# Block-sparse attention: the last batch's denominators inverted in PSUM, the other batches blended on GpSimd

## The edit

For the last batch the denominators stay on the chip: TensorE multiplies `sums` with the selecting matrix's other half, which puts each denominator on the 8 rows of its head in PSUM (`divide`), and VectorE inverts them there, 128x512 at a time, and multiplies by the gates, which are loaded spread. The compressed part is scaled ahead by GpSimd (`rest`), and the blend is shared by GpSimd and VectorE. Half 0 is handled inside the last two groups' steps. For batches 0 to 2 the way through DRAM stays, but all four blending operations go from VectorE to GpSimd, some pieces come later, and the projection takes a single bank instead of a score slot. ScalarE no longer issues transfers of the last denominators, and 12 filling matmuls (`warm`) stand where 16 and 20 stood.

```diff
-            if at == GROUPS - 1:
+            if b == B - 1 and at >= 2:
+                ends = {(2, 0): [("gates_in", 0), ("rest_in", 0)], (2, 3): [("rest", 0), ("rest_in", 1)],
+                        (2, 6): [("rest", 1), ("gates_in", 1)],
+                        (3, 2): [("divide", 0, 0)], (3, 4): [("divide", 0, 1)], (3, 5): [("numerators", 0), ("blend", 0)],
+                        (3, 6): [("divide", 1, 0)]}
+                for what, *half in ends.get((at, n), ()):
+                    yield what, b, *half
+            elif at == GROUPS - 1:
                 ends = {4: [("gates_in", 0)], 5: [("numerators", 0), ("below", 0)], 6: [("under", 0)]}
...
-                        3: [("under", 1)], 4: [("spread", 0)], 6: [("scale", 0), ("invert", 1), ("keep", 1)],
-                        7: [("blend", 0)]}
+                        3: [("under", 1)], 4: [("spread", 0)], 6: [("invert", 1), ("keep", 1)],
+                        7: [("scale", 0), ("blend", 0)]}
...
-                ends = {0: [("project", 0), ("spread", 1)], 2: [("scale", 1)], 3: [("blend", 1)], 4: [("project", 1)]}
+                ends = {1: [("spread", 1)], 2: [("project", 0)], 4: [("scale", 1), ("blend", 1)], 7: [("project", 1)]}
...
             last = B - 1
-            yield "invert", last, 0
-            yield "keep", last, 0
+            yield "project", last, 0
             yield ("weigh", *pending)
             yield ("sum", *pending)
-            yield "gates_in", last, 1
-            yield "spread", last, 0
+            yield "divide", last, 1, 1
             yield "numerators", last, 1
-            yield "below", last, 1
-            yield "warm", 16, last
-            yield "under", last, 1
-            yield "scale", last, 0
-            yield "blend", last, 0
-            yield "project", last, 0
-            yield "warm", 20, last
-            yield "invert", last, 1
-            yield "keep", last, 1
-            yield "spread", last, 1
-            yield "scale", last, 1
             yield "blend", last, 1
+            yield "warm", 12, last
             yield "project", last, 1
...
-                 "numerators": (key_ring, "act", 2), "project": (score_ring, "dve", 1)}
+                 "numerators": (key_ring, "act", 2), "divide": (score_ring, "dve", 1),
+                 "project": (key_ring, "dve", 1)}
...
+                def rest(b, half):
+                    there = compressed[:, b, columns(half)]
+                    pool.wait_ge(*rest_in.at(16 * 2 * (half + 1)))
+                    settle(pool.tensor_tensor(there, there, factor[:, 0, :], ALU.mult))
+                    pool.tensor_tensor(there, there, factor[:, 1, :], ALU.mult).then_inc(*rest_made.one())
+
+                def blend(b, half):
+                    no, first = HALVES * b + half, numerators[:, half, 0, :]
+                    pool.wait_ge(*key_act.at(one("numerators", b, half).over))
+                    if b == B - 1:
+                        pool.wait_ge(*rest_made.at(half + 1))
+                        pool.wait_ge(*divided.at(half + 1))
+                        settle(pool.tensor_tensor(first, first, last_gates[half][0], ALU.mult))
+                        pool.tensor_tensor(first, first, compressed[:, b, columns(half)], ALU.add).then_inc(*blended.one())
+                        return
+                    if b:
+                        pool.wait_ge(*key_full.at(one("project", b - 1, half).n))
+                    pool.tensor_tensor(factor[:, 1, :], numerators[:, half, 0, :], factor[:, 1, :], ALU.mult)
+                    settle(pool.tensor_tensor(factor[:, 2, :], numerators[:, half, 1, :], factor[:, 2, :], ALU.mult))
+                    settle(pool.tensor_tensor(factor[:, 1, :], factor[:, 1, :], factor[:, 2, :], ALU.add))
+                    pool.tensor_tensor(mixed[:, half, :], factor[:, 1, :], factor[:, 0, :],
+                                       ALU.add).then_inc(*mixed_made.one())
...
+                def divide(b, half, kind):
+                    use = one("divide", b, half, kind)
+                    pe.wait_ge(*key_act.at(one("weigh", GROUPS * (b + 1) - 1, half, kind).over))
+                    if kind == 0:
+                        wait_empty(pe, use, score_empty)
+                    for quad in range(GROUPS):
+                        made = pe.matmul(use.slot[32 * quad:32 * (quad + 1), kind, :], select[:, 1, :],
+                                         sums[:, kind, quad, columns(half)], start=True, stop=True)
+                    made.then_inc(*(score_full if kind else scaled).one())
...
+                def divide(b, half, kind):
+                    use, gate = one("divide", b, half, kind), last_gates[half][kind]
+                    below = use.slot[:, kind, :]
+                    dve.wait_ge(*(score_full.at(use.n) if kind else scaled.at(half + 1)))
+                    settle(dve.reciprocal(below, below))
+                    dve.wait_ge(*last_gates_in[half].at(16 * 2))
+                    dve.tensor_tensor(gate, below, gate, ALU.mult).then_inc(*(score_dve if kind else divided).one())
+
                 def blend(b, half):
-                    no = HALVES * b + half
-                    dve.wait_ge(*factor_in.at(16 * 3 * (no + 1)))
+                    if b < B - 1:
+                        return
+                    first, second = numerators[:, half, 0, :], numerators[:, half, 1, :]
                     dve.wait_ge(*key_act.at(one("numerators", b, half).over))
-                    if b:
-                        dve.wait_ge(*score_full.at(one("project", b - 1, half).n))
-                    dve.tensor_tensor(factor[:, 1, :], numerators[:, half, 0, :], factor[:, 1, :], ALU.mult)
-                    settle(dve.tensor_tensor(factor[:, 2, :], numerators[:, half, 1, :], factor[:, 2, :], ALU.mult))
-                    settle(dve.tensor_tensor(mixed[:, half, :], factor[:, 1, :], factor[:, 2, :], ALU.add))
-                    dve.wait_ge(*blended.at(no + 1))
-                    dve.tensor_tensor(mixed[:, half, :], mixed[:, half, :], factor[:, 0, :],
-                                      ALU.add).then_inc(*mixed_made.one())
+                    dve.wait_ge(*score_dve.at(one("divide", b, half, 1).over))
+                    settle(dve.tensor_tensor(second, second, last_gates[half][1], ALU.mult))
+                    dve.wait_ge(*key_full.at(one("project", b - 1, half).n))
+                    dve.wait_ge(*blended.at(half + 1))
+                    dve.tensor_tensor(mixed[:, half, :], first, second, ALU.add).then_inc(*mixed_made.one())
```

More of the change, by code:

```diff
@@ L1984, in sparse_stage @@
         block_inverse_rows = factor[:, 0:HALVES, :]
+        last_gates = [[mean_rows[:, 0, :], mean_rows[:, 1, :]], [mean_rows_v[:], factor[:, 2, :]]]
         numerators = q_value[:].rearrange("p h (a q) -> p h a q", a=2)
@@ L1992, in sparse_stage @@
          scored, ranked, picked_out, chosen_in, table_in, peaks_made, weighed,
-         below_out, last_below_out, inverted, factor_out, factor_in, blended, mixed_made, step, pool_step) = net.signals(
+         below_out, rest_in, rest_made, divided, scaled, inverted, factor_out, factor_in, blended, mixed_made, step, pool_step) = net.signals(
             "early_loads loads begun key_full key_act key_dve score_full score_dve halved means_made gates_out biased "
@@ L1996, in sparse_stage @@
             "scored ranked picked_out chosen_in table_in peaks_made weighed "
-            "below_out last_below_out inverted factor_out factor_in blended mixed_made step pool_step")
+            "below_out rest_in rest_made divided scaled inverted factor_out factor_in blended mixed_made step pool_step")
         (gather_in,) = net.signals("gather_in", unused=True)
@@ L2001, in sparse_stage @@
         under_in = net.signals("under_in0 under_in1")
+        last_gates_in = net.signals("last_gates_in0 last_gates_in1")
         stack_in = net.signals("stack_in0 stack_in1")
@@ L2265, in sparse_stage @@
                 key_ring.add(ps[:, 7, :])
-            if piece[0] in takes:
+            if piece[0] == "divide" and piece[3]:
+                uses[piece] = uses["divide", *piece[1:3], 0]
+            elif piece[0] in takes:
                 ring, by, count = takes[piece[0]]
@@ L2352, in below @@
                 def below(b, half):
-                    if b == B - 1 and half:
-                        return
                     sp.wait_ge(*key_act.at(one("weigh", GROUPS * (b + 1) - 1, half, 1).over))
@@ L2360, in below, with last_gates_in_, rest_in_ @@
                                          sums[at:at + 1, kind, :, columns(half)]).then_inc(*below_out.dma())
+                def last_gates_in_(half):
+                    if half:
+                        sp.wait_ge(*rest_made.at(2))
+                    else:
+                        sp.wait_ge(*key_full.at(one("block_power", B - 1, 1, GROUPS - 1).n))
+                        sp.wait_ge(*gates_out.at(16))
+                    for k in range(2):
```

(46 more changed lines are left out.)

## The program it belongs to

```python
def _L1_attn_a_ref(hidden_states, Wq, bq, Wk, bk, Wv, bv, Wg, bg, Wo, bo):
    ...
    gates = jax.nn.sigmoid(hidden_states @ Wg + bg)
    ck = k.reshape(B, nh, nblocks, BLOCK, hd).mean(axis=3)
    cv = v.reshape(B, nh, nblocks, BLOCK, hd).mean(axis=3)
    compressed_out = _attn(q, ck, cv)
    ...
    selected_out = _attn(q, sel_k, sel_v)
    ...
    sliding_out = _attn(q, k, v, mask=wmask[None, None])
    g = gates[:, None]
    out = g[..., 0:1] * compressed_out + g[..., 1:2] * selected_out + g[..., 2:3] * sliding_out
    out = out.transpose(0, 2, 1, 3).reshape(B, L, H)
    return out @ Wo + bo
...
    x = x + _L1_attn_a_ref(_layernorm(x, axis=-1), ...)
```

## Where the time went without the edit

| | |
|---|---|
| time, median of 3 runs | 3876.97 us (3868.96 to 3891.06) |
| the profiled execution | 3863.82 us, span 3862.0 us |
| TensorE matmul, busy | 3192.9 us (83%) |
| VectorE, busy | 2807.8 us (73%) |
| ScalarE, busy | 2308.1 us (60%) |
| GpSimd, busy | 1239.8 us (32%) |

### Profiler output for the unedited kernel

The page is one execution under the profiler, slowest core; times in us unless marked ns, Lnnn a source line. Parts: engine busy times, 40 slices in busy tenths (PEclk is TensorE's granted clock), DMA queues, the critical chain, the costliest instruction groups (busy, mean ns, idle before and its releaser), DMA issues. The chain is left out here.

```text
span 3862.0 us, 92355 instructions
## 1 busy us (share of the span) xinstructions
PE 3192.9 (83%) x38480; PEld 1472.6 (38%) x38480; DVE 2807.8 (73%) x4293; ACT 2308.1 (60%) x3868; POOL 1239.8 (32%) x1018
## 2 busy tenths in 40 slices
PE   6999999899867777689979888887995676876799
PEld 2222222256511121156633233333543564654445
DVE  8898899587779999977755677756445667657643
ACT  3888888766554555356643377775645555543565
POOL 1101100045537786735534010001005665552100
PEclk7999999999967788799989899988996666656799
DMA  4101010100010010010036112201000000000000
GB/s 104 29 9 29 14 24 8 33 6 2 11 33 17 17 28 22 17 34 2 2 61 95 18 27 38 39 23 50 1 10 3 4 4 4 4 3 3 31 9 15
DMA packets 136037, 84.90 MB, mean 22 GB/s; under 512 B 92386, under 2 KB 107283, under 8 KB 135491
## 3 DMA queue, kind: packets, MB, share of 16 engines
q1 hardware_dynamic: 132870, 74.71, 9.0%
q0 software_dynamic: 2688, 4.20, 0.7%
q10 hardware_dynamic: 64, 0.07, 0.0%
HBM read 47.23 MB, written 18.33 MB: 17 GB/s over the span
## 5 line engine op out<-in xcount | busy, mean ns | idle before, releaser
L997 DVE TENSOR_REDUCE attn_peak_halves<-attn_ps 128x2 f32<-128x1024 f32 x512 | 601.6, 1219 | 55.2 <-PE attn_ps L828 47.6
L950 ACT ACTIVATE attn_weights<-attn_ps 128x512 f32<-128x512 f32 x1024 | 531.1, 601 | 97.9 <-PE attn_ps L856 97.8
L1258 POOL TENSOR_TENSOR moe_hidden<-moe_exact,moe_hidden 128x512 f16<-128x512 f32 x256 | 297.2, 1165 | 331.7 <-ACT moe_hidden L1242 323.3
L3707 POOL TENSOR_TENSOR delta_q<-delta_q,delta_weighted 128x512 f32<-128x512 f32 x240 | 325.2, 1382 | 236.5 <-ACT delta_weighted L4101 236.2
L254 PE MATMUL moe_ps<-moe_xT_halves,moe_w_halves 128*128 128x512 f16 x1536 | 364.0, 384 | 9.2 <-DVE moe_w_halves L1275 5.9
L3005 DVE TENSOR_REDUCE sparse_peak<-sparse_ps 128x4 f32<-128x1024 f32 x256 | 299.3, 1219 | 93.9 <-PE sparse_ps L2632 93.9
L1793 POOL TENSOR_TENSOR mamba_out_c<-mamba_states,mamba_c_rep 128x1024 f32<-128x1024 f32 x128 | 301.7, 2369 | 169.7 <-DVE mamba_states L1860 132.1
L856 PE MATMUL attn_ps<-attn_q_stack,attn_k_stack 50*128 50x512 f16 x1024 | 321.3, 385 | 27.5 <-ACT attn_weights L950 7.1
L254 PE MATMUL ffn_ps<-ffn_layers,ffn_h_halves 128*128 128x512 f16 x1536 | 334.4, 379 | 3.6 <-ACT ffn_gate L3250 3.6
L1579 PE MATMUL mamba_ps<-mamba_stack,mamba_spread 96*128 96x512 bf16 x512 | 196.7, 489 | 136.5 <-DVE mamba_states L1860 74.2
L1860 DVE TENSOR_TENSOR_SCAN mamba_states<-mamba_decays,mamba_ps 128x1024 f32<-128x1024 f32 x128 | 292.7, 2287 | 16.9
(11 more groups left out here) (454 smaller groups left out, 6328.7 us busy)
## 6 DMA issues: line engine op xcount, KB each, us to landing
mamba_stack<-mamba_parts SPq DMA_DIRECT2D x96, 128.0 KB, 2.4
sparse_factor<-sp_factor SPq DMA_DIRECT2D x24, 256.0 KB
sp_halves<-sparse_parts SPq DMA_DIRECT2D x8, 512.0 KB, 3.0
ffn_h<-in_h SPq DMA_DIRECT2D x4, 1024.0 KB, 8.0
attn_q_stack<-attn_halves SPq DMA_DIRECT2D x96, 32.0 KB
attn_k_stack<-attn_halves SPq DMA_DIRECT2D x96, 32.0 KB
attn_halves<-attn_hp SPq DMA_DIRECT2D x8, 384.0 KB, 3.1
attn_q_stack<-attn_peak_rows SPq DMA_DIRECT2D x128, 2.0 KB
```

The costliest lines, as they stand in the source:

```text
L950: act.activation(weights[:, at % 2, h, :], use.slot, ACT.Exp).then_inc(*key_act.one())
L997: dve.tensor_reduce(peak_halves[:, turn % PEAKS, keys, at:at + 2], use.slot, AX_X, ALU.max).then_inc(*score_dve.one())
L1258: pool.tensor_tensor(low, exact_sb[:, i % 3, :], hidden[:, i // EB % 3, i % EB, 0, :], ALU.subtract).then_inc(*hidden_low.one())
L3707: pool.tensor_tensor(so_far, so_far, weighted[:, half, :], ALU.add).then_inc(*long_added.one())
```

## Expected

Transfers were taken to bound the stage's end, TensorE and VectorE each other in the other batches. About 13 us at the end plus 3 us there made 16 us less, 3861 us; range 3845 to 3874.

## Timing with the edit

The kernel now needs 0.5% less time.

| | before | after |
|---|---|---|
| time, median of 16 runs each | 3873.27 us (3861.39 to 3891.06) | 3855.09 us (3839.34 to 3867.66) |
| ratio after/before, 95% interval | | 0.995 (0.9937 to 0.9963) |
| the profiled execution | 3863.82 us, span 3862.0 us | 3856.28 us, span 3854.5 us |

The kernel became 18.2 us faster by the medians, half a per cent. The two profiled executions differ by only 7.5 us, because the one of after came to the scores of this stage 8.3 us later: the first exponential of 384 columns begins at 2184.80 us before and at 2193.08 us after. The traces show the same 11587 TensorE matmuls up to there, and no piece that the change moves stands ahead of that landmark.

What follows compares the result with a forecast made beforehand.

Steps and rivals of the forecast that it cites:

- the end of the stage: Block-sparse stage, behind the last sum: removing both DRAM round trips of the denominators gains about 13 us.
- The sum for the end: Last batch's end: 27 us before, less 10 us remaining, less 3 us of moved work, gains about 13 us.
- 10 us that stay: Half 1 behind the last sum: spreading, reciprocal 3.35 us, VectorE operations, projection, residual add and hand-overs, about 10 us.
- the work of half 0 that moves into the busy groups: Three spreadings and a projection, where TensorE is busy 27.0 of 30 us, move the last sum by about 3 us.
- the 2.1 us: Half 1's projection behind the last sum, taken as 2.1 us from the profile before.
- three products and sums: VectorE's operations for half 1 behind the last sum, taken as 0.69 us.
- The rest of the change: Batches 0 to 2: blending goes to GpSimd and the score banks lose an occupant, given 3 us.
- The reason given for not counting all 16 us: Batches 0 to 2: TensorE and VectorE limit each other, so 16 us freed on VectorE counts as 3 us.
- The feared way to a slower kernel: Four dependent GpSimd operations, some 6 us a half, delay peaks; TensorE waits in six places; 3900 us; slower had chance 0.05.

## Looking back

### Why the prediction was right

The forecast was 3861 us, 16 us less, in a range from 3845 to 3874; the kernel took 3855.09 us, 18.2 us less, at a ratio of 0.995 (0.9937 to 0.9963). It had called "within half a per cent" the likeliest and "faster by over half a per cent" nearly as likely; the ratio fell on the line between them.

**The main cause is the end of the stage, as forecast.** Behind the last sum of the last batch nothing else was left to run, and transfers set the time: the spread loads that end half 0's trip through DRAM (half 0 is the first 512 tokens), then the whole trip of half 1. From the last sum to the next stage it took 27.2 us before and 11.2 us after. With the last batch's new way alone the end also took 11.2 us, and the kernel was 13.1 us faster (ratio 0.9969, 0.9952 to 0.9987). With the last batch's old way put back and the rest of the change kept, the end took 28.3 us.

**The sum for the end held, though three of its terms were off.** The forecast was 27 us less 10 us that stay, less 3 us for the work of half 0 that moves into the busy groups: 13 us. What stays measured 11.2 us: 1.19 us from the sum to the reciprocal, 3.40 for that, 0.79, 1.43 and 0.74 for three more VectorE operations, 1.27 from the projection's start to the residual add, 0.69 for the add, and 1.69 from there to the next stage. The projection took 1.16 us and not 2.1: its granted clock was 1.00 here, and 0.50 where the 2.1 us had been read. The last step, the hand-over to the next stage, took 1.69 us where before it had taken 0.35. One of the three products and sums took 1.39 us and not 0.69, beside GpSimd. Together they make most of the 1.2 us by which the end is longer than forecast. The moved work, from the last maximum to the last sum, measured 31.9, 31.4 and 31.7 us in the three kernels with the new last batch, against 30.0 and 27.4 us in the two with the old one. That is 3.0 us by the means, the forecast's figure; but the two old ones alone differ by 2.6 us, at granted clocks of 0.83 and 0.88, so this term is borne out only roughly, and that it fits so well is partly luck.

**The rest of the change was perhaps undersized.** The forecast gave 3 us to blending batches 0 to 2 on GpSimd and to the freed score slot. That half alone made the kernel 7.2 us faster (0.9976, 0.9957 to 0.9995), and the whole change is 5 us faster than its last-batch half. So it is worth some 5 to 7 us by the medians, with an interval that reaches from 2 to 17 and holds the forecast's 3. Where in the stage this gain arises is not shown: with that half alone the two stretches between the first numerators of batches 0, 1 and 2 took 213.2 us together, against 212.8 before. The reason given for not counting all 16 us was right: VectorE did 16.6 us less blending there and waited for TensorE's scores 99.5 us in place of 82.2, so nearly all the freed time became waiting.

**The feared way to a slower kernel was there, but small and elsewhere.** The fear was that four dependent GpSimd operations would hold up the peaks that GpSimd also splits, for 6 us in six places. GpSimd's operations took 1.27 us each and fitted between two lots of peaks: all 30 lots began with GpSimd waiting for VectorE's maxima. The splitting even became faster in just those six places. With the blends on VectorE its three operations took 0.67, 0.52 and 0.61 us there, and with the blends on GpSimd 0.30, 0.29 and 0.26 us, as everywhere else; whether that is where the middle's gain comes from, no run tests. But half 0's blend is placed later and ends later on GpSimd, half 1's spread factors wait for it in the transfer queue, and 12 loads behind them come to stand right in front of the next rows of peaks: TensorE waited 2.53 and 3.83 us for these, and behind each wait its granted clock was 0.50 for 3 us or more. Putting the 12 loads earlier only moved the wait, to 2.21 and 2.27 us for other rows of peaks, behind which the granted clock was 1.00, and left the time at a ratio of 0.9951. How much of the middle's gain these waits eat is not settled.

### What to carry to other kernels

At the end of a stage, where no other work is left, count the trips through DRAM that end behind the last result: VectorE sat idle 7 to 8 us for each of the two here, with the DMA engines busy for a quarter of the end (mean share 0.25), and inverting every denominator eight times over, in place, was far cheaper (a reciprocal of 3.37 us for each kind, only the last of them behind the last sum, for a dense one of 0.94 us). Work taken off an engine need not pay where another engine ends its waits; see in the trace whether its freed time turns up as waiting on another, as 16.6 us freed came back as 17.3 us of waiting here. When an operation moves to an engine where it ends later, follow what its end releases in the transfer queue, for what stands behind it there moves too: 12 loads that had been issued 7.1 us ahead of the peaks came to stand 1.5 us ahead of them.

### What the hardware showed that was not expected

**The hand-over to the next stage did not follow the projection.** Three kernels have the new end: the changed one, the one with the last batch's new way alone, and the changed one with the query stack's loads earlier. In them VectorE's wait for the projection and its idle time ahead of the next stage's first instruction traded off, and their sum stayed: 1.32 + 1.70, 2.05 + 0.96 and 1.74 + 1.27 us, 3.0 us each time. The eight projection matmuls took 1.16, 1.89 and 1.58 us, at granted clocks of 1.00, 0.57 and 0.68, and the end took 11.2 us in all three. So in that form a faster projection gained nothing; the profile names TensorE's sequencer as the last to reach the stage's end, and does not show what it did.

**The same VectorE product took twice as long beside GpSimd, and only one of two.** Two rows of GpSimd after, at the end of the stage, in the timeline's columns:

```profile
2616.89 1.26 POOL L2495 TENSOR_TENSOR sparse_q_value<-sparse_q_value,sparse_mean_rows_v 128x512 f32<-128x512 f32 x1 [9.29 <-ACT sparse_q_value L2924]
2618.23 1.26 POOL L2496 TENSOR_TENSOR sparse_q_value<-sparse_q_value,sparse_xT 128x512 f32<-128x512 f32 x1
```

VectorE's product at 2618.65 us, with both inputs in SBUF, took 1.39 us in place of 0.69: it ended 0.55 us after GpSimd's second operation had. The product at 2617.86 us, which also ran beside GpSimd but has one input in PSUM, took 0.69 us. The maxima, read from PSUM, kept their length too with GpSimd's blends beside them (mean 1219 ns before, 1217 ns after). This agrees with the Trainium skill, page "SBUF — State Buffer", section "SBUF: two separate sides": VectorE and GpSimd share one pair of ports, held for a whole instruction, and a VectorE operation with two SBUF inputs contends for it with a GpSimd operation that reads SBUF. So the blends of batches 0 to 2 could go to GpSimd without slowing the maxima, while the last blend, split over both engines, paid for it. The slow peak splitting of the kernel before fits this with the roles changed: it ran beside VectorE's blends, whose two products kept their 0.68 and 0.70 us, and took about twice as long.
